# The last join of a blocked triangular inverse, computed on its 64x64 corner alone

**Trace summary.** The page is one execution under the profiler, slowest core; times in us unless marked ns, Lnnn a source line. Parts: engine busy times, 40 slices in busy tenths (PEclk is TensorE's granted clock), DMA queues, the critical chain, the costliest instruction groups (busy, mean ns, idle before and its releaser), DMA issues.

```text
span 595.1 us, 14264 instructions
## 1 busy us (share of the span) xinstructions
PE 512.7 (86%) x5097; PEld 394.5 (66%) x5104; DVE 439.9 (74%) x1206; ACT 430.1 (72%) x783; POOL 206.1 (35%) x462
## 2 busy tenths in 40 slices
PE   2679855887899974999789997999899999999996
PEld 2569843665777753777567775777677776667775
DVE  6787886688677845778757776788677778786775
ACT  2376875688478852887658874987788779898994
POOL 6210236288683585038800785038500000000000
PEclk9899996899899995999989998999999999999999
DMA  7800000100100200020000100020000000000000
GB/s 203 232 1 2 1 0 6 41 2 7 44 2 15 54 1 10 2 58 2 10 5 13 50 1 10 2 59 2 10 3 19 1 2 2 19 2 2 20 2 19
DMA packets 23772, 13.93 MB, mean 23 GB/s; under 512 B 8424, under 2 KB 21904, under 8 KB 23696
## 3 DMA queue, kind: packets, MB, share of 16 engines
q1 hardware_dynamic: 23344, 12.80, 8.2%
q10 hardware_dynamic: 352, 0.15, 0.1%
HBM read 10.06 MB, written 2.89 MB: 22 GB/s over the span
## 4 chain that ended last, share of the span: by engine, by line
PE 36%; POOL 28%; DVE 11%; issue 10%; DMA 8%; ACT 5%; SPq 2%; DVEq 0%; ACTq 0%; POOLq 0%
PE bank L1398 13%; POOL w2f L441 13%; PE bank L1411 12%; POOL w2f L439 12%; DMA w2f<-lt_blocks 4%; DVE w1f L1064 3%; PE bank L1296 2%; DMA lt_blocks<-LT 2%; PE bank L1276 1%; PE bank L1182 1%; ACT w1f L618 1%; ACT w2f L614 1%; SPq L276 1%; DVE x_all L1042 1%; PE bank L1388 1%
## 5 line engine op out<-in xcount | busy, mean ns | idle before, releaser
L1064 DVE TENSOR_TENSOR w1f<-w2f,w1f 128x512 f16<-128x512 f32 x256 | 186.5, 728 | 89.9 <-ACT w1f L618 87.7
L1398 PEld LDWEIGHTS bank<-w2p,w1f 128*128 128x128 f16 x3072 | 194.4, 99 | 80.8 <-DVE x_all L1042 12.9
L614 ACT ACTIVATE w2f<-bank,b1s 128x512 f32<-128x512 f32 x256 | 177.8, 694 | 85.7 <-PE bank L1411 58.7
L1398 PE MATMUL bank<-w2p,w1f 128*128 128x128 f16 x3072 | 217.1, 222 | 12.7 <-DVE x_all L1042 12.6
L1411 PE MATMUL bank<-xp,w1p 128*128 128x512 f16 x768 | 213.5, 388 | 4.7 <-issue 2.3
L618 ACT ACTIVATE w1f<-bank,b1s 128x512 f16<-128x512 f32 x256 | 177.0, 691 | 0.6 <-PE bank L1398 0.6
L439 POOL TENSOR_TENSOR w2f<-w2f 128x128 f32<-128x128 f32 (+30 forms) x186 | 72.2, 388 | 137.8 <-DMA w2f<-lt_blocks 123.7
L1411 PEld LDWEIGHTS bank<-xp,w1p 128*128 128x128 f16 x768 | 68.1, 99 | 42.1 <-issue 7.1
L1042 DVE SCALAR_TENSOR_TENSOR x_all<-bank,gates,x_all 128x128 f32<-128x128 f32 (+1 forms) x256 | 86.9, 342 | 4.4 <-issue 2.5
L441 POOL TENSOR_TENSOR w2f<-w2f 128x128 f32<-128x128 f32 (+30 forms) x186 | 75.8, 408 | 14.6
L1276 PE MATMUL bank<-X,LT 128*128 128x128 f32 x192 | 26.5, 281 | 1.4 <-ACT X L542 1.4
(11 more groups left out here) (204 smaller groups left out, 578.9 us busy)
## 6 DMA issues: line engine op xcount, KB each, us to landing
w2f<-lt_blocks SPq DMA_DIRECT2D x6, 512.0 KB, 4.4
x_all<-in_L_attn_out_dram SPq DMA_DIRECT2D x4, 512.0 KB, 6.8
w1f<-in_L_ffn_W_dram SPq DMA_DIRECT2D x1, 2048.0 KB, 10.5
w2f<-in_L_ffn_W_dram SPq DMA_DIRECT2D x8, 256.0 KB, 7.0
out_dram<-x_all SPq DMA_DIRECT2D x8, 256.0 KB, 2.6
lt_blocks<-LT SPq DMA_DIRECT2D x24, 16.0 KB, 1.5
x_blocks<-w2f SPq DMA_DIRECT2D x6, 64.0 KB, 1.5
w2f<-x_blocks SPq DMA_DIRECT2D x24, 16.0 KB, 1.8
```

The lines of the kernel that those rows point to most:

```text
L614: act.activation(hf[u % 2], bank[UP[u % 2]][:, :], ACT.Relu, bias=b1s[:, e, c:c + 1], scale=H_SCALE).then_inc(m["hf"], 1)
L1064: dve.tensor_tensor(hp[e % 2][:, 1, c, :], hf[u % 2], hp[e % 2][:, 0, c, :], ALU.subtract).then_inc(m["hlo"], 1)
L1398: ins = pe.matmul(tl(DOWN[e % 2])[:, i, :], hp[e % 2][:, a, c, i * P:(i + 1) * P], w2p[:, w, e, c, :], start=(c == 0 and j == 0), stop=(c ...
```

**Old kernel.**

| what | value |
|---|---|
| median of three runs | 596.46 us |
| profiled execution: time, span | 596.78 us, 595.1 us |
| TensorE matmul busy | 512.7 us (86%) |
| TensorE weight load busy | 394.5 us (66%) |
| VectorE busy | 439.9 us (74%) |
| ScalarE busy | 430.1 us (72%) |
| GpSimd busy | 206.1 us (35%) |
| chain that ended last | TensorE 36%, GpSimd 28%, VectorE 11%, issue 10%, DMA 8% |

**Reference program.**

```python
M = jnp.tril(-(wk_scaled @ jnp.swapaxes(wk, -1, -2)) * L_mask, -1)
A = solve_triangular(eye - M, jnp.broadcast_to(eye, M.shape), lower=True, unit_diagonal=True)
...
v_new = A_i @ vsc_i - A_i @ wkd_i @ S
o_i = rkd_i @ S + intra_i @ v_new
S = ced_i[..., None, None] * S + wkp_i @ v_new
```

**Modification.** The last join (level 6) of the six groups in the slots is computed where it is not zero: the mask at that level keeps rows 64 to 127 of columns 0 to 63 alone. The first product takes 64 moving columns per tile instead of 128, with the same 128x128 stationary tile; the mask works on 64 columns; the second product has 64 stationary and 64 moving columns; and the addition over 128x512 becomes a copy of 64x256 elements into the corner of `XT`. Semaphores and the order of the stages stay.

```diff
+            def corner_tn(n, h, bk):            # VectorE
+                a = att[h]
+                dve.wait_ge(a["T_ps"], level(n, LEVELS - 1))
+                dve.tensor_tensor(Tn[h][:, :, 0:HALF], tl(bk[0])[:, :, 0:HALF],
+                                  join[:, LEVELS - 1, 0:HALF].unsqueeze(1).to_broadcast([P, TILES, HALF]), ALU.mult).then_inc(a["Tn"], 1)
+            def corner_a(n, h, bk):
+                a = att[h]
+                dve.wait_ge(a["last_ps"], nth(n))
+                dve.tensor_copy(XT[h][0:HALF, :, HALF:P], tl(bk[1])[0:HALF, :, HALF:P]).then_inc(a["A"], 1)
...
                 if u == at["t6"]:
-                    att_tn(n, h, ATT, SOLVED + 1)
+                    corner_tn(n, h, ATT)
                 if u == at["xc6"]:
-                    att_x(n, h, ATT, SOLVED + 1)
+                    corner_a(n, h, ATT)
...
+            def corner_t(n, h, bk):             # TensorE
+                a = att[h]
+                pe.wait_ge(a["X"], solved_one(n))
+                for i in range(TILES):
+                    ins = pe.matmul(tl(bk[0])[:, i, 0:HALF], LT[h][:, i, :], X[h][:, i, 0:HALF], start=True, stop=True)
+                ins.then_inc(a["T_ps"], 1)
+            def corner_xc(n, h, bk):
+                a = att[h]
+                pe.wait_ge(a["Tn"], level(n, LEVELS - 1))
+                pe.wait_ge(a["XT"], solved_one(n))
+                for i in range(TILES):
+                    ins = pe.matmul(tl(bk[1])[0:HALF, i, HALF:P], Tn[h][:, i, 0:HALF], XT[h][:, i, HALF:P],
+                                    start=True, stop=True)
+                ins.then_inc(a["last_ps"], 1)
...
                 if u == at["t6"]:
-                    att_t(n, h, ATT, SOLVED + 1)
+                    corner_t(n, h, ATT)
                     att_turn(n, h, ATT, SOLVED)
                 if u == at["xc6"]:
-                    att_xc(n, h, ATT, SOLVED + 1)
+                    corner_xc(n, h, ATT)
```

More of the change, by code:

```diff
@@ L26 @@
 LEVELS = 7
+HALF = 64
 SOLVED = 5
```

**Forecast.** TensorE is close to full, but GpSimd's solve and the gate waits close four slots; only the last corner counts, 0.5 to 0.8 us. 596.46 less 0.6 gives 595.9 us, range 592.5 to 598.5.

**Outcome.** Change in run time: +0.34%.

The changed kernel takes 597.0 us (median of 22 runs, 594.81 to 599.41) against 595.32 us for the kernel before (22 runs): a ratio of 1.0034, 95% interval 1.0019 to 1.0050. So it is slower, by 1.7 us between the medians and by about 2 us by the ratio. The profiled execution, 594.81 us with a span of 593.0 us, is the shortest of the 22; its span says nothing about the loss, its parts do.

What follows compares the result with a forecast made beforehand.

Steps and rivals of the forecast that it cites:

- The solve neither reads the corner nor waits for it: GpSimd's solve, which closes four of the slots: claimed independent of the corner, with no time put on any effect.
- VectorE's operation: VectorE's mask (0.69 us) and copy: each to fall to about half, beside other units' matmuls while TensorE has other work.
- The first product: Corner's first half on TensorE, 64 moving columns: almost nothing back, since the uncut weight load, 0.97 us, paces it.
- The second product: Corner's second half on TensorE, loading and moving 64 columns: 0.95 us to fall to about 0.5 us.
- TensorE time saved ahead of the waits for the gate: Corners before the gate's transposes: savings only lengthen the waits, 2.54 us at 295.6 and 1.72 us at 428.0.
- the last corner: Near 474 us, alone on TensorE's chain to the end: 0.45 us, with shorter drains 0.5 to 0.8 us in all.
- The rival that was named: The 1.72 us gate wait, past 2.2 us, drops the clock: 1.9 us, about 597.8 us; no chance of its own.

**Why the prediction was wrong.**

The forecast was 595.9 us, 0.6 us less than the median known then, with a range of 592.5 to 598.5. The measured 597.0 us lies in the range, but the kernel is slower, by 0.34% (interval 0.19% to 0.50%).

**Main cause.** The corner's copy on VectorE works on 64 of the 128 partitions, and it holds up GpSimd, which is in the middle of the row-by-row solve that the router's gate, and through it TensorE, waits for. In the changed kernel a GpSimd operation that met the copy took 1.28 to 1.36 us in each of the last three slots that wait for a solve; during the old 128x512 addition such operations took 0.26 to 0.29 us. The three solves of those slots grow from 89.2 us together to 90.4 us (89.1 and 90.4 us in a second pair of profiles). With that copy alone put into the kernel before, the ratio was 1.0028 (1.0011 to 1.0045); with the whole change but the copy moved to ScalarE, 1.0009 (0.9987 to 1.0032). Nine measurements of kernels with the 64-partition operation on VectorE, where the gate still waits for the solve, gave ratios from 1.0009 to 1.0040, mean 1.0027; four without it (the kernel before repeated, the narrow mask alone, a short addition on 128 partitions, the copy on ScalarE) gave 0.9986 to 1.0013, mean 0.9999.

**The step that failed** is "The solve neither reads the corner nor waits for it". That is true of the program's semaphores and was taken for independence. VectorE's operation was counted as its own 0.69 us becoming 0.42 us, beside other work, and what it does to GpSimd was put at nothing. The profile before already showed two GpSimd operations of nearly one size at 0.27 us beside the addition and 0.59 us beside VectorE's subtraction: the coupling was there to be read, though not that a narrower operation would make it worse.

**What was right.** The first product gave almost nothing back: 1.05 us per group with 64 moving columns against 1.11 us with 128. By the Trainium skill, page "TensorE: Matmul & The Clock Gate", section "LDWEIGHTS (loading the stationary operand)", a weight load costs by its columns. The trace agrees: the loads of the first product, still 128 columns wide, take 5.8 / 6 = 0.97 us as before, and those of the second, 64 wide, 3.2 / 6 = 0.53 us. The second product lost 0.43 us, forecast as 0.45. TensorE time saved ahead of the waits for the gate was indeed lost in them. From the last such gate to the end, where the last corner does lie on TensorE's path, the span fell from 595.1 - 428.04 = 167.06 us to 593.0 - 426.24 = 166.76 us: 0.3 us, where 0.5 to 0.8 was forecast.

**The rival that was named**, a fall of TensorE's granted clock, came to 597.8 us, near the measured time, and is not what happened. It asked that TensorE's last wait for the gate, grown past 2.2 us, drop the clock. It grew to 2.67 us, and the windows of the changed kernel around it (PE busy, PEclk) show full clock:

```profile
424.00:426.00 2.00, 0.00 (x0) 1.00 0.16 41
426.00:428.00 2.00, 1.74 (x16) 1.00 0.16 25
428.00:430.00 2.00, 2.00 (x25) 1.00 0.00 0
```

Matmuls put into the waits raised the mean granted clock from 0.958 to 0.964, and the ratio stayed at 1.0036 (1.0009 to 1.0064).

**What stays open.** The three longer solves account for about 1.2 us. The solve ahead of them, which the gate at about 230 us waits for, counts too: with it the growth is 2.1 us in the first pair of profiles (116.8 to 118.9) and 1.3 us in the second (117.0 to 118.3). The last corner gives back 0.3 us, of a loss of 1.7 to 2 us. Part of the rest may be the clock: the mean granted clock was 0.9594 over 139 runs of the kernel before and 0.9575 over 34 of the changed kernel, and among the runs of the kernel before 0.001 less of it went with about 0.35 us more, so an estimate is 0.7 us. With the copy on ScalarE it was 0.9597, against 0.9600 for the kernel before in that round; no run shows what lowers it. And the solve's length also depends on how its operations fall against VectorE's subtractions: with a short addition on all partitions it was about as long, 90.1 us, at a ratio of 1.0013 (0.9994 to 1.0032).

**The version that beats both.** An addition on VectorE that waits for GpSimd's solve stood ahead of the gate in VectorE's order of instructions. With that addition moved eight units later, the kernel before takes 574.83 us, a ratio of 0.9647 (0.9611 to 0.9683), and the changed kernel 572.95 us, 0.9614 (0.9573 to 0.9654); a second time 575.77 and 574.49 us. The waits for the gate are gone from TensorE. There the change is 1.3 to 1.9 us ahead, but the intervals overlap, so that it is faster there is not shown.

**What to carry to other kernels.**

When a wait for one engine ends the stage, read who slows that engine down, not only who signals it: one GpSimd operation of 0.3 us grew to 1.3 us beside a VectorE copy with which it shares no data. Before narrowing an operation to fewer partitions, look at its neighbours in the timeline; here the same 64x256 copy on ScalarE cost nothing that could be measured. And where the saved time falls ahead of a wait, move the wait first: taking one in-order addition out from in front of the gate was worth 20 to 21 us, the narrower join behind it 1 to 2 us at most, not clear of the noise.

**What the runs showed of the hardware.**

A VectorE operation on 64 partitions that reads PSUM (copy or addition, 0.42 us) held GpSimd's operations of the solve, usually 0.27 to 0.42 us long. The 37 that began 0.09 to 0.22 us into it took 0.68 to 1.11 us longer than usual, as a rule until the VectorE work behind it was done; the 10 that began in its first 0.07 us took their usual time. On 128 partitions, reading PSUM as well, neither the 0.69 us addition (0.26 to 0.29 us) nor the 0.42 us mask (47 operations, none longer than usual) held them. The distance between starts says the same as the durations: after the held operation at 412.81 us the next began at 414.17 us, and during the old addition at 415.59 us the next began at 415.94 us.

The Trainium skill, page "SBUF — State Buffer", section "SBUF: two separate sides", says that GpSimd shares a port pair with VectorE operations that have two SBUF inputs or run in a two-port mode, that whichever starts first has it for the whole instruction, and that the other blocks. The subtraction with two SBUF inputs agrees: a GpSimd operation that began behind its start took 0.59 us instead of 0.3, and one already under way kept its 0.29 us. The copy from PSUM is not of the first kind, nothing here shows that it is of the second, and it held GpSimd all the same, even when a second copy and not a subtraction came next; what the 64 partitions do there no run shows.

A f32 product of four 128x128 tiles took 1.05 us instead of 1.11 us with half the moving columns, and 0.68 us with half the stationary ones as well.
